# Conditional residual mix on one core: weights mixed on 32x32 array tiles, and W1 and W2 loaded on SyncE's queue

**Profile.** How to read it: one execution, slowest core, us unless ns; L and a number is a source line. 1 busy time by engine, 2 the same in 40 slices (tenths; PEclk the granted TensorE clock), 3 DMA queues, 4 the chain that set the end, 5 groups by cost and what they waited for, 6 DMA issues and landing times.

```text
span 166.7 us, 2422 instructions
## 1 busy us (share of the span) xinstructions
PE 122.4 (73%) x1058; PEld 42.7 (26%) x1058; DVE 56.1 (34%) x65; ACT 83.8 (50%) x86; POOL 8.5 (5%) x10
## 2 busy tenths in 40 slices
PE   0145551069999999999999999999999999930000
PEld 0034230013333333333333333333333333300000
DVE  1000369931433343334433344333433344330000
ACT  0303089401775577656776567755776567760000
POOL 8900200000000000000000000000000000000000
PEclk9999999999999999999999999999999999997555
DMA  5999999999999999999999999999999999999993
GB/s 180 417 408 395 426 419 421 425 419 423 415 427 415 385 342 366 431 417 425 427 427 421 431 419 431 431 423 425 421 432 421 423 431 417 431 423 427 434 423 155
DMA packets 9968, 67.60 MB, mean 405 GB/s; under 512 B 1252, under 2 KB 1766, under 8 KB 1766
## 3 DMA queue, kind: packets, MB, share of 16 engines
q10 hardware_dynamic: 5350, 33.89, 49.0%
q1 hardware_dynamic: 4608, 33.56, 49.0%
HBM read 33.89 MB, written 33.55 MB: 405 GB/s over the span
## 4 chain that ended last, share of the span: by engine, by line
PE 70%; DVE 8%; DMA 7%; ACT 2%; ACTq 1%; issue 1%
PE psum L315 67%; DMA b_sb<-in_L_cond_b_dram 7%; DVE blocks L242 7%; ACT ring L183 1%; PE psum L280 1%; DVE bias_mixed L227 1%; PE psum L293 0%; DVE att_blocks L218 0%; PE psum L269 0%; ACTq L150 0%; PE psum L271 0%; PE psum L274 0%; ACTq L149 0%; ACTq L148 0%; ACT exps L165 0%
## 5 line engine op out<-in xcount | busy, mean ns | idle before, releaser
L315 PE MATMUL psum<-ring,blocks 64*64 64x512 f32 x1024 | 112.3, 599 | 9.2 <-DVE blocks L242 9.2
L183 ACT ACTIVATE ring<-psum,bias_mixed 64x1024 f32<-64x1024 f32 x64 | 71.0, 1109 | 47.8 <-PE psum L315 47.4
L250 DVE TENSOR_SCALAR ring<-psum,bias_mixed 128x1024 f32<-128x1024 f32 x32 | 41.1, 1284 | 72.7 <-PE psum L315 72.7
L315 PEld LDWEIGHTS psum<-ring,blocks 64*64 64x64 f32 x1024 | 37.2, 136 | 85.0 <-issue 74.3
L173 ACT COPY blocks<-psum 32x512 f32<-32x512 f32 x16 | 9.4, 586 | 4.3 <-PE psum L280 4.1
L242 DVE TENSOR_TENSOR blocks<-psum,eyes 32x512 f32<-32x512 f32 x16 | 11.0, 688 | 0.3
L136 POOL MEMSET blocks<- 128x8192 f32 x1 | 6.9, 6924 | 0.0
L280 PE MATMUL psum<-att_blocks,wturned 32*128 32x512 f32 x16 | 4.2, 1133 | 2.6 <-DVE bias_mixed L227 1.7
L257 PE MATMUL psum<-identity,cond_sb 128*128 128x128 f32 x1 | 0.5, 473 | 6.1 <-DMA cond_sb<-in_cond_dram 6.1
L160 ACT ACT_TABLE_LOAD x1 | 1.3, 1283 | 5.0 <-issue 5.0
L208 DVE TENSOR_REDUCE neg_max<-psum 128x1 f32<-128x8 f32 x1 | 0.2, 167 | 9.7 <-PE psum L271 9.7
(11 more groups left out here) (29 smaller groups left out, 12.2 us busy)
## 6 DMA issues: line engine op xcount, KB each, us to landing
ring<-in_x_dram SPq DMA_DIRECT2D x32, 1024.0 KB, 16.2
out_dram<-ring ACTq DMA_DIRECT2D x32, 1024.0 KB, 20.1
w_sb<-in_L_cond_W_dram ACTq DMA_DIRECT2D x2, 64.0 KB
wsets<-in_L_cond_weight_dram ACTq DMA_DIRECT2D x1, 128.0 KB, 14.6
cond_sb<-in_cond_dram ACTq DMA_DIRECT2D x1, 64.0 KB, 5.3
b_sb<-in_L_cond_b_dram ACTq DMA_DIRECT2D x2, 0.5 KB
w_sb<-in_L_cond_W_dram ACTq DMA_DIRECT2D x1, 4.0 KB
b_sb<-in_L_cond_b_dram ACTq DMA_DIRECT2D x1, 0.0 KB
```

The costliest lines, as they stand in the source:

```text
L183: last = nc.scalar.activation(ring[there, out_slot(n), 1, ro, :], out_rows(ro, 1)[here, :], ACT.Identity, bias=bias_mixed[here, ro, 1, n:n ...
L250: nc.vector.tensor_scalar(ring[:, out_slot(n), 0, ro, :], out_rows(ro, 0), bias_mixed[:, ro, 0, n:n + 1], None, ALU.add).then_inc(straight ...
L315: last = nc.tensor.matmul(out_rows(ro, j)[half * C:(half + 1) * C, b * BANK:(b + 1) * BANK], blocks[rows, 2 * n + j, ri, ro, :, :].rearran ...
```

**Starting point.**

| what | value |
|---|---|
| time, median of 3 runs | 168.69 us (167.6 to 169.02) |
| the profiled execution: its own time, span | 168.53 us, 166.7 us |
| moved by DMA | 67.60 MB, mean 405 GB/s; DMA engines busy in nearly all slices |
| main-loop matmuls (L315) | x1024, busy 112.3 us, from 35.00 to 147.4 us |
| ACT adds of the main loop (L183), 64x1024 | 1109 ns each |
| DVE adds of the main loop (L250), 128x1024 | 1284 ns each |
| carrying the mixed weights to blocks, 32x512 | 16 on DVE (L242), 688 ns each; 16 on ACT (L173), 586 ns each |
| mixing matmuls (L280), 32x512 | x16, busy 4.2 us |
| GpSimd's zeros of blocks (L136) | 6.92 us, from 1.41 us |
| weights landed and turned on GpSimd (L138) | starts at 18.44 us |
| loads of small inputs on ACT's queue | issued between 0.74 and 4.94 us |

**Task.**

```python
def ref(x, embedding, W0, b0, W1, b1, W2, b2, weight, bias_k):
    h = jax.nn.gelu(embedding @ W0 + b0, approximate=False)
    h = jax.nn.gelu(h @ W1 + b1, approximate=False)
    att = jax.nn.softmax((h @ W2 + b2) / T, axis=-1)
    agg_w = jnp.einsum('bk,koi->boi', att, weight[..., 0])
    agg_b = att @ bias_k
    out = jnp.einsum('boi,bih->boh', agg_w, x) + agg_b[:, :, None]
    return out
# result: x + ref(x, cond_128, ...)
# x 128x64x1024, cond_128 128x128, K = 8 sets of weights of 64x64, T = 1.0
```

**Change tried.** The mixing matmuls now take a 32x32 tile of the array each, with 128 columns: 64 for the blocks of the same half of input and output rows (`mix(0)`), then 64 for the crossed ones (`mix(1)`). Partition group w of PSUM then holds the samples whose blocks belong to partition group w, so DVE and ACT carry them with four instructions each, 128 partitions by 1024 elements. A mask per partition (`sample_mask`) is multiplied in, which writes the zeros of the block-diagonal too, and GpSimd's fill with zeros is gone. `att_t` is copied before `att_blocks` is made, and the bias matmuls go ahead of the mixing. W1 and W2 are issued on SyncE's queue behind the first 1 MiB of x.

```diff
--- before.py
+++ after.py
@@ -46,7 +46,7 @@
         blocks = sb("blocks", [P, QUADS, 2, 2, 2, Q])
         wsets = sb("wsets", [P, SETS, 2 * C])
         wturned = sb("wturned", [P, SETS, 2, 2, Q])
-        att_blocks = sb("att_blocks", [P, TG, B])
+        att_blocks = sb("att_blocks", [P, T, TG, QUADS])
         cond_sb = sb("cond_sb", [B, P])
         w0_sb = sb("w0_sb", [P, P])
         w1_sb = sb("w1_sb", [P, P])
@@ -57,7 +57,9 @@
         ones = sb("ones", [1, B])
         identity = sb("identity", [P, P])
         group_mask = sb("group_mask", [P, TG])
+        sample_mask = sb("sample_mask", [P, 2])
         eyes = sb("eyes", [P, Q])
+        sample_eyes = sb("sample_eyes", [P, 2, Q])
         cond_t = sb("cond_t", [P, B])
         h1_t = sb("h1_t", [P, B])
         h2_t = sb("h2_t", [P, B])
@@ -85,30 +87,29 @@
         x_in = [sem(f"x_in{k}") for k in range(SLOTS)]
         stored = [sem(f"stored{k}") for k in range(SLOTS)]
         identity_zeroed, identity_ready = sem("identity_zeroed"), sem("identity_ready")
-        ones_ready, blocks_zeroed, wsets_turned = sem("ones_ready"), sem("blocks_zeroed"), sem("wsets_turned")
+        ones_ready, samples_ready, wsets_turned = sem("ones_ready"), sem("samples_ready"), sem("wsets_turned")
         cond_turned, cond_copied = sem("cond_turned"), sem("cond_copied")
         h1_summed, h1_ready, h2_summed, h2_ready = sem("h1_summed"), sem("h1_ready"), sem("h2_summed"), sem("h2_ready")
         logits_ready, max_ready, exps_ready, inv_ready = (sem("logits_ready"), sem("max_ready"), sem("exps_ready"),
                                                           sem("inv_ready"))
         att_ready, att_turned, att_copied = sem("att_ready"), sem("att_turned"), sem("att_copied")
         mask_ready, eyes_ready, att_blocked = sem("mask_ready"), sem("eyes_ready"), sem("att_blocked")
+        sample_eyes_ready = sem("sample_eyes_ready")
         bias_widened, bias_summed, bias_ready = sem("bias_widened"), sem("bias_summed"), sem("bias_ready")
-        set_mixed = sem("set_mixed")
+        same_mixed, cross_mixed = sem("same_mixed"), sem("cross_mixed")
         blocks_same, blocks_cross = sem("blocks_same"), sem("blocks_cross")
         multiplied = sem("multiplied")
         straight_added, crossed_added = sem("straight_added"), sem("crossed_added")
 
         block = ctx.enter_context(nc.Block())
 
-        def mixed_weights(s, ro, ri, w):
-
-            c = 2 * ro + ri
-            return (psum[c * Q:(c + 1) * Q, s * TR * BANK:(s + 1) * TR * BANK]
-                    .rearrange("p (a n w) -> p n a w", n=QUADS, w=T)[:, :, :, w])
-
-        def block_places(s, ro, ri, w):
-            return (blocks[w * Q:(w + 1) * Q, :, ri, ro, w % 2, :]
-                    .rearrange("p n (a s) -> p n a s", s=SETS)[:, :, :, s])
+        def mixed_weights(crossed, ro):
+
+            return (psum[:, crossed * TR * BANK:(crossed + 1) * TR * BANK]
+                    .rearrange("p (m e n) -> p e n m", e=2, n=QUADS)[:, ro, :, :])
+
+        def block_places(crossed, ro, u):
+            return blocks[:, :, ro ^ crossed, ro, u, :]
 
         def out_rows(ro, j):
 
@@ -126,6 +127,9 @@
                     sp.wait_ge(stored[before % SLOTS], 32 * (before // SLOTS + 1))
                 for j in range(2):
                     sp.dma_start(ring[:, n % SLOTS, j, :, :], x_quads[2 * n + j]).then_inc(x_in[n % SLOTS], 16)
+                    if n == 0 and j == 0:
+                        sp.dma_start(w1_sb[:], w1).then_inc(w1_in, 16)
+                        sp.dma_start(w2_sb[:], w2).then_inc(w2_in, 16)
 
         @block.gpsimd
         def _(pool):
@@ -133,7 +137,6 @@
             pool.wait_ge(identity_zeroed, 1)
             nc.gpsimd.affine_select(out=identity[:], in_=identity[:], compare_op=ALU.not_equal, fill=1.0, base=0,
                                     pattern=[[-1, P]], channel_multiplier=1).then_inc(identity_ready, 1)
-            nc.gpsimd.memset(blocks[:], 0.0).then_inc(blocks_zeroed, 1)
             pool.wait_ge(wsets_in, 16)
             nc.gpsimd.tensor_copy(wturned[:].rearrange("p s o i q -> p (s o) i q"),
                                   wsets[:].rearrange("p s (o q i) -> p (s o) i q", o=2, i=2)).then_inc(wsets_turned, 1)
@@ -148,9 +151,7 @@
             act.dma_start(cond_sb[:], cond).then_inc(cond_in, 16)
             act.dma_start(w0_sb[:], w0).then_inc(w0_in, 16)
             act.dma_start(b0_sb[:], b0.rearrange("(a p) -> a p", a=1)).then_inc(w0_in, 16)
-            act.dma_start(w1_sb[:], w1).then_inc(w1_in, 16)
             act.dma_start(b1_sb[:], b1.rearrange("(a p) -> a p", a=1)).then_inc(w1_in, 16)
-            act.dma_start(w2_sb[:], w2).then_inc(w2_in, 16)
             act.dma_start(b2_sb[:], b2.rearrange("(a k) -> a k", a=1)).then_inc(w2_in, 16)
             act.dma_start(wsets[:].rearrange("p s m -> p (s m)"),
                           weight.rearrange("k (g o) i a -> g k (o i a)", g=TR * TG)).then_inc(wsets_in, 16)
@@ -165,13 +166,13 @@
             nc.scalar.activation(exps[:], logits_ps, ACT.Exp, bias=neg_max[:],
                                  accum_out=exp_sum[:]).then_inc(exps_ready, 1)
 
-            act.wait_ge(blocks_zeroed, 1)
-            for s in range(SETS):
-                act.wait_ge(set_mixed, s + 1)
-                for ro in range(2):
-                    for w in range(T):
-                        last = nc.scalar.copy(block_places(s, ro, 1 - ro, w), mixed_weights(s, ro, 1 - ro, w))
-                last.then_inc(blocks_cross, 1)
+            act.wait_ge(samples_ready, 1)
+            act.wait_ge(cross_mixed, 1)
+            for ro in range(2):
+                for u in range(2):
+                    last = nc.scalar.activation(block_places(1, ro, u), mixed_weights(1, ro), ACT.Identity,
+                                                scale=sample_mask[:, u:u + 1])
+            last.then_inc(blocks_cross, 1)
 
             act.wait_ge(bias_ready, 1)
             for n in range(EIGHTS):
@@ -201,6 +202,14 @@
                                     axis=AX.XY, op=ALU.max).then_inc(mask_ready, 1)
             nc.vector.tensor_reduce(out=eyes[:], in_=identity[:].rearrange("p (t q) -> p q t", t=T),
                                     axis=AX.X, op=ALU.max).then_inc(eyes_ready, 1)
+            nc.vector.tensor_reduce(out=sample_mask[:],
+                                    in_=identity[:].rearrange("p (i u q) -> p u i q", i=2, u=2),
+                                    axis=AX.XY, op=ALU.max).then_inc(samples_ready, 1)
+            dve.wait_ge(eyes_ready, 1)
+            dve.wait_ge(samples_ready, 1)
+            nc.vector.tensor_tensor(out=sample_eyes[:], in0=eyes[:].unsqueeze(1).to_broadcast([P, 2, Q]),
+                                    in1=sample_mask[:].unsqueeze(2).to_broadcast([P, 2, Q]),
+                                    op=ALU.mult).then_inc(sample_eyes_ready, 1)
             dve.wait_ge(cond_turned, 1)
             nc.vector.tensor_copy(cond_t[:], cond_ps).then_inc(cond_copied, 1)
 
@@ -214,11 +223,13 @@
                                     ALU.mult).then_inc(att_ready, 1)
 
             dve.wait_ge(att_turned, 1)
+            nc.vector.tensor_copy(att_t[:], att_ps[0:K, :]).then_inc(att_copied, 1)
             dve.wait_ge(mask_ready, 1)
-            nc.vector.tensor_tensor(out=att_blocks[:], in0=att_ps.unsqueeze(1).to_broadcast([P, TG, B]),
-                                    in1=group_mask[:].unsqueeze(2).to_broadcast([P, TG, B]),
+            nc.vector.tensor_tensor(out=att_blocks[:],
+                                    in0=att_ps.rearrange("p (n w) -> p w n", w=T).unsqueeze(2)
+                                    .to_broadcast([P, T, TG, QUADS]),
+                                    in1=group_mask[:].unsqueeze(1).unsqueeze(3).to_broadcast([P, T, TG, QUADS]),
                                     op=ALU.mult).then_inc(att_blocked, 1)
-            nc.vector.tensor_copy(att_t[:], att_ps[0:K, :]).then_inc(att_copied, 1)
 
             dve.wait_ge(bias_summed, 1)
             for j in range(2):
@@ -230,18 +241,15 @@
             last.then_inc(bias_ready, 1)
 
 
-            dve.wait_ge(blocks_zeroed, 1)
-            dve.wait_ge(eyes_ready, 1)
-            for s in range(SETS):
-                dve.wait_ge(set_mixed, s + 1)
-                for ro in range(2):
-                    c = 2 * ro + ro
-                    eye = (eyes[c * Q:(c + 1) * Q, :].rearrange("p (a s) -> p s a", s=SETS)[:, s:s + 1, :]
-                           .to_broadcast([Q, QUADS, TR * TG]))
-                    for w in range(T):
-                        last = nc.vector.tensor_tensor(out=block_places(s, ro, ro, w), in0=mixed_weights(s, ro, ro, w),
-                                                       in1=eye, op=ALU.add)
-                last.then_inc(blocks_same, 1)
+            dve.wait_ge(sample_eyes_ready, 1)
+            dve.wait_ge(same_mixed, 1)
+            for ro in range(2):
+                for u in range(2):
```

(46 more changed lines are left out.)

**Outcome.** The kernel now needs 1.0% less time.

| | before | after |
|---|---|---|
| time, median of 8 runs each | 168.93 us (167.6 to 169.41) | 166.97 us (166.86 to 167.31) |
| ratio to before | | 0.9899, 95% interval [0.9874, 0.9924] |
| profiled execution: span | 166.7 us | 165.3 us |
| main loop's first matmul | 35.00 us | 26.95 us |
| first store issued | 45.72 us | 38.31 us |

The account below looks back on a forecast made before the run. DMA was taken to bound the kernel with 67.60 MB; an earlier first store would close most of a hole worth 1.6 us plus about 0.2, and no more could be won. Forecast 167.1 us, range 165.8 to 169.2.

Parts of the forecast that it names:

- a hole in the DMA's work: DMA queues from 56 to 64 us: 338 and 340 GB/s instead of 422, losing 1.6 us, the slice before about 0.2.
- The ceiling: Whole kernel: no more than the loss at 56 to 64 us can be won, for the bytes stay.
- The loads: Prologue: without W1 and W2 ahead of b2, logits at about 11.7 us, mixing from about 15.8 instead of 19.15 us.
- The new mixing: Prologue: mixing grows from 16 records to 256, taking 7 us for the first half and 4 to 5 for the second.
- The failed term: Mixing: 53 ns per 128 columns at an idle array's slow rate, from the old mixing's 8 records in 2.09 us.
- the array speed up between the halves of the mixing: Mixing: 7 us for the first half, then 4 to 5 us for the second once the array has sped up.
- The rival with 110 ns for a record and its weight load: Mixing takes 28 us, main loop starts near 48 us, total about 178 us; slower by over 1% had 0.13.
- the main loop at full speed from the start: Main loop: starts at about 31.5 instead of 35.0 us, and full speed gives about 2 us more.
- the forecast 40 us: End of the prologue: first store near 40 us, so loads and stores overlap before the ring runs out.

**Why the prediction was right, and where its steps missed.**

The forecast was 167.1 us (165.8 to 169.2), with faster by over 1% and within 1% about equally likely. Measured were 166.97 us, ratio 0.9899 [0.9874, 0.9924], at the edge between the two.

**The main cause.** The kernel is bound by DMA, and the change gains only by closing a hole in the DMA's work. The ring holds ten slots of x; with the first store at 45.72 us the nine free slots were full before a slot had been stored. Stores alone then had to feed the DMA, and the main loop yields them at 305 GB/s (2 MiB in 6.87 us) where the DMA moves 425; from 56 to 64 us the queues moved 338 and 340 GB/s. With the change the first store is at 38.31 us and the same stretch has 428 GB/s. This is shown by the run that kept the whole change and only held the main loop back, by doing ACT's copies to `blocks` three times over: with its first store at 45.35 us it took 168.77 us, ratio 1.0015 to the kernel before [0.9989, 1.0041], and moved 387 and 346 GB/s in that stretch. Of the two parts of the change, the moved loads of W1 and W2 bring the gain by themselves (167.13 us), the new mixing alone about half of it (167.86).

| what was run | first store, us | time, us |
|---|---|---|
| whole change | 38.31 | 166.97 |
| only the loads moved | 40.84 | 167.13 |
| only the new mixing | 43.76 | 167.86 |
| whole change, main loop held back | 45.35 | 168.77 |
| kernel before | 45.72 | 168.60 (beside the runs of this table), 168.93 (beside the whole change) |
| whole change, held back further | 55.22 | 177.81 (one run) |

**The ceiling held, as far as the noise allows.** The prediction said that no more than the hole can be won, 1.6 to 1.8 us, because the bytes stay. The prologue shrank by 8.05 us; the time fell by 1.7 us by the ratio (1.3 to 2.1 by its interval; the medians differ by 1.96), and the profiled span by 1.4. The kernels with the first store at 40.84 and at 38.31 us have the same ratio, 0.9904 and 0.9899: there is nothing left to gain between them. That the gain follows the hole exactly isn't shown: with only the new mixing a mere 0.2 us of the hole was left, and yet it gained 0.74 us (0.4 to 1.3).

**The loads: right in direction, short in size.** Taking W1 and W2 off ACT's queue was expected to bring the logits to about 11.7 us and the mixing to 15.8 us. Measured: the last logits matmul from 10.01, mixing from 14.27 us, against 19.15 us before. In the kernel before, two small inputs of 64 KB and of 4 KB each held up the one behind them by 3.3 to 3.4 us. From 2 to 8 us the two queues of the kernel before moved (queue: packets, MB, share of the engines' time):

```profile
q1 hardware_dynamic: 294, 2.15, 86.5%
q10 hardware_dynamic: 286, 0.13, 7.5%
```

They get nearly the same number of packets, 294 and 286, while x has 94% of the bytes: a packet of 512 bytes or less waits for one of about 7 KB. So 128 rows cost some three microseconds, however short the rows. Moving only the 4 KB of W2 behind the first load of x brought the b2 matmul 3.6 us and the first store 2.6 us forward. A part of it, 1.1 us at b0 and 1.7 at b1, came to inputs ahead of W2 in the queue: while W2's short packets passed on the queue of x, ACT's queue moved 153 packets in a microsecond instead of 64. This agrees with the Trainium skill, "DMA: Bandwidth & Descriptors", section "Queues, rings and completion order": each DMA engine goes round between the queues that have work, a packet at a time.

**The new mixing: cheaper than estimated.** Expected were 11 to 12 us for its 256 records, from 53 ns each at the slow rate. Measured: 203 records in 4.22 us, or 21 ns each, then a gap of 2.69 us, then 53 records in 1.43 us; 8.35 us in all. The failed term is the price of one small record. It was taken from the old mixing, whose matmuls use four row groups of the array, and the 53 ns don't even follow from the row that it names: 2.09 us for 8 records of 512 columns are 65 ns per 128 columns, and 53 is nearly what the main loop's slow period gives (0.86 us for four records of 512 columns, or 54 ns per 128). The estimate also had the array speed up between the halves of the mixing. The trace shows an even pace: from 14.93 to 17.57 us, 34 weight loads in each 0.66 us; and the last 53 records are no faster, 27 ns each. That more of the sixteen 32x32 tiles work at once than four row groups did would give the lower price; this is argued and was not tried by itself. The rival with 110 ns for a record and its weight load, which would have started the main loop at 48 us, was off by a factor of five. The Trainium skill says in "TensorEngine Tiling (Array Packing)", section "Performance Considerations", that each matmul has some 60 cycles of overhead. At 2.4 GHz that is 25 ns, an estimate from that page; the trace has a record every 21 ns, which is 42 ns for each matmul of two records. Per record the figure is somewhat high, per matmul it is low, and the measured number decides.

**A step that was wrong: the main loop at full speed from the start.** The prediction counted 2 us for an array sped up by the mixing. The weight loads of the kernel after (start, length, idle before) show otherwise:

```profile
31.25 0.28 PEld L328 LDWEIGHTS psum<-ring,blocks 64*64 64x64 f32 x4 [0.58 <-issue]
32.10 0.28 PEld L328 LDWEIGHTS psum<-ring,blocks 64*64 64x64 f32 x4 [0.58 <-issue]
...
33.31 0.16 PEld L328 LDWEIGHTS psum<-ring,blocks 64*64 64x64 f32 x4 [0.27 <-issue]
33.74 0.16 PEld L328 LDWEIGHTS psum<-ring,blocks 64*64 64x64 f32 x4 [0.27 <-issue]
```

Until about 32.9 us the period of four loads is 0.86 us, as at the main loop's start in the kernel before, and then 0.43 us. TensorE had been idle for 4.3 us, while ACT copied the crossed blocks out of PSUM. From its first matmul to the first store it takes 11.36 us after and 10.72 before. In all seven kernels the main loop began at the long period and changed to the short one after 2.7 to 5.9 us.

In the kernel that held the main loop back the clock of this step can be read (start:end, length, busy PE PEld DVE ACT POOL, PEclk, DMA share, GB/s):

```profile
37.00:38.00 1.00, 1.00 (x8) 0.28 (x4) 0.00 (x0) 0.00 (x0) 0.00 (x0) 0.50 1.07 442
39.00:40.00 1.00, 1.00 (x16) 0.39 (x12) 0.00 (x0) 0.00 (x0) 0.00 (x0) 1.00 0.94 393
```

At a granted clock of 0.50, the 1.2 GHz level, 8 records of the main loop fall into a microsecond, and at 1.00, 2.4 GHz, 16. In the kernel after the column shows 1.00 up to here, but its trace has no record of the clock before 32.81 us, where full speed begins; in the kernel before the first one stands at 39.55 us, again where the period changes. So the slow start is most likely the same 1.2 GHz level there, which the column doesn't show.

The first store came near the forecast 40 us (38.31) by luck: the mixing was overestimated by 3 us and the loads by 1.5, against this miss of 2 to 3.

**What the forecast didn't have.** The kernel after moves less at the start: second and third slice 388 and 390 GB/s, before 417 and 408, and over the first four slices 0.3 us less. The W1 and W2 packets among x may be the reason. The kernel with only the loads moved has 397 and 387, the one with only the new mixing 422 and 411; but the kernel held back, which loads as the kernel after does, has 399 and 407. So this loss isn't shown to come with the change.

**Still open.** The gap of 2.69 us in the middle of the mixing, after the 203rd of 256 records, is ended by nothing that the profile names. It stood in every kernel with the new mixing (2.69, 2.73, 3.29 and 3.13 us). The DMA has a queue for instructions, and it is at work just there. From 18 to 21.3 us of the kernel after:

```profile
q8 instruction: 1, 0.02, 2.1%
```

This packet of 16 KB starts at 18.82 us, 0.3 us into the gap; in the other three it starts 0.4 to 0.8 us into it. A wait for instructions would look like this, but no run tested it, and packets of this queue during the main loop leave no such gap. Since the hole is closed, the gap costs nothing here.

**What to carry to other kernels.**

Where DMA is busy from end to end, a faster prologue is worth only the hole that the late start leaves in the DMA's work: find the slices in which GB/s drops, sum the missing bytes, and take that as the ceiling. If a ring of buffers sits between loads and stores, compare the time of the first store with the time at which the loads fill the ring: well before that point an earlier store gains nothing (40.84 to 38.31 us: 0.16 us), well past it each microsecond of delay costs about one (45.35 to 55.22 us: 9.0 us, one run).

Small inputs on a second queue beside a bulk load are priced by rows: two loads of 128 rows cost 3.3 to 3.4 us each whether they had 4 KB or 64 KB. On the queue of the bulk load, behind its first part, they no longer alternate with it.

**What the hardware showed that was not expected.**

- Two DMA queues share by packets and not by bytes: 294 and 286 packets from 2 to 8 us, with 2.15 and 0.13 MB. Moving 4 KB in 128 rows to the other queue brought the last small input 3.6 us forward, and those ahead of it 1.1 and 1.7 us.
- Matmuls on 32x32 tiles with 128 float32 columns ran at one record per 21 ns, each with its own weight load. The main loop's 64x64 tiles with 512 columns take 107 ns per record at full rate (four in 0.43 us).
- In the kernel that held the main loop back, PEclk is 0.50, the 1.2 GHz level, from 24 to 36 us while TensorE had nearly nothing to do, and stays there for the main loop's first 2.7 us; then it is 1.00, and the pace doubles.
- In the kernel after, the column has PEclk 1.00 between 26.95 and 33 us while the matmuls go at half their later rate, and the trace's clock records begin only at 32.81 us. Before the first record the spacing of the matmuls tells more than the column.
